# Handing over from the projections to attention: where the first swaps of rows are issued, when the last compressed rows are stored, what ScalarE waits for first, and how the choice of experts is dealt out

**Trace summary.** One profiled execution on the slowest core, in us unless ns is written; L12 is line 12 of the kernel. 1 busy time (PEld: TensorE's weight loads), 2 busy tenths in 40 slices (PEclk: granted clock), 3 DMA queues, 4 the chain that ended last, 5 costly groups with the idle time before them and its releaser, 6 DMA issues. The chain is left out here.

```text
span 3817.8 us, 77728 instructions
## 1 busy us (share of the span) xinstructions
PE 3723.3 (98%) x24340; PEld 2377.1 (62%) x24340; DVE 3382.2 (89%) x4656; ACT 2810.9 (74%) x4075; POOL 865.8 (23%) x796
## 2 busy tenths in 40 slices
PE   7969999999999999999999999999999999999999
PEld 5744444444444444444444444444499999999999
DVE  8869999999999999999999999999777777777799
ACT  5757787778787877877787878777766666666555
POOL 2205544520000000000000000000166666666500
PEclk9989999999999999999999999999999999999999
DMA  7954554544444444434444444443366666666697
GB/s 265 355 224 149 152 170 148 167 137 137 126 137 126 131 132 119 139 114 138 120 137 126 137 126 135 128 122 118 113 205 218 218 217 218 219 217 219 213 367 272
DMA packets 397300, 659.74 MB, mean 173 GB/s; under 512 B 140141, under 2 KB 288750, under 8 KB 361136
## 3 DMA queue, kind: packets, MB, share of 16 engines
q1 hardware_dynamic: 349984, 449.85, 38.0%
q0 software_dynamic: 45200, 208.52, 15.8%
q10 hardware_dynamic: 2048, 0.53, 0.1%
HBM read 453.07 MB, written 138.81 MB: 155 GB/s over the span
## 5 line engine op out<-in xcount | busy, mean ns | idle before, releaser
L1125 ACT ACTIVATE at_ex<-at_st 128x1024 f32<-128x1024 f32 x1024 | 1047.1, 1023 | 123.0 <-PE at_st L1280 103.6
L1293 PE MATMUL at_pv<-at_ex,at_v 128*64 128x512 f32 x4096 | 992.8, 606 | 0.0
L1148 ACT ACTIVATE at_fr<-at_fr 128x512 f32<-128x512 f32 x1024 | 600.0, 586 | 342.9 <-PE at_fr L1303 291.4
L975 DVE TENSOR_REDUCE at_mx<-at_fr 128x1 f32<-128x512 f32 x1024 | 704.1, 688 | 126.2 <-PE at_fr L1300 73.7
L986 DVE TENSOR_TENSOR at_sum<-at_sum,at_ex 128x1024 f32<-128x1024 f32 x512 | 624.9, 1220 | 12.3 <-ACT at_ex L1125 1.2
L1577 POOL DMA_INDIRECT seam_stage<-in_w,keep_widx x142 | 139.0, 979 | 1954.3 <-DVE at_rotk L951 1879.8
L1293 PEld LDWEIGHTS at_pv<-at_ex,at_v 128*64 128x64 f32 x4096 | 248.8, 136 | 509.3 <-issue 493.9
L1303 PE MATMUL at_fr<-at_kfar,at_qh 64*128 64x512 f32 x1024 | 466.7, 456 | 19.1 <-DVE at_mx L975 11.3
L1300 PE MATMUL at_fr<-at_kdif,at_qh 64*128 64x512 f32 x1024 | 471.8, 461 | 4.6 <-DVE at_mx L975 2.4
L1300 PEld LDWEIGHTS at_fr<-at_kdif,at_qh 64*128 64x128 f32 x1024 | 188.5, 184 | 418.9 <-issue 412.4
L1769 PE MATMUL ex_h<-ex_xT,ex_w 128*128 128x256 f32 x3408 | 423.3, 284 | 4.2 <-issue 4.2
(11 more groups left out here) (183 smaller groups left out, 5666.2 us busy)
## 6 DMA issues: line engine op xcount, KB each, us to landing
at_cq<-scr_c SPq DMA_DIRECT2D x62, 1024.0 KB, 6.2
at_ck<-scr_c SPq DMA_DIRECT2D x62, 1024.0 KB
scr_v<-pj_v SPq DMA_DIRECT2D x64, 512.0 KB, 6.9
at_swpq<-at_rawq SPq DMA_DIRECT2D x128, 256.0 KB
at_swpk<-at_rawk SPq DMA_DIRECT2D x128, 256.0 KB, 6.5
at_v<-scr_v SPq DMA_DIRECT2D x64, 512.0 KB, 6.9
mid_rec<-scr_rec SPq DMA_DIRECT2D x256, 128.0 KB
scr_o<-mid_oT SPq DMA_DIRECT2D x64, 512.0 KB, 4.2
```

Source lines behind the costliest of these rows:

```text
L975: e.reduce_max(mx[k // QB][:, h * QB + k % QB:h * QB + k % QB + 1], fr[h][:, :], AX.X).then_inc(s_tr[h], 1)
L1125: e.activation(ex[k][:, :, :], st[u % 2][:, :, :], ACT.Exp, scale=SCALE).then_inc(s_exp, 1)
L1148: e.activation(fr[h][:, :], fr[h][:, :], ACT.Relu).then_inc(s_pos[h], 1)
L1293: mm = e.matmul(pv[n][rows[h], :], v[i.u][:, kt, rows[h]], ex[kt][:, h, :], start=(kt == 0), stop=(kt == KT - 1))
```

**Starting point.**

| what | us |
|---|---|
| median of 3 runs | 3816.84 |
| the profiled execution's own time | 3819.37 |
| its span in the profile | 3817.8 |
| TensorE (PE) matmul busy | 3723.3 (98%) |
| VectorE (DVE) busy | 3382.2 (89%) |
| ScalarE (ACT) busy | 2810.9 (74%) |
| GpSimd (POOL) busy | 865.8 (23%) |

**Computes.**

```python
xn = layernorm(x)
# attention
h = layernorm(xn) * ln_scale + ln_bias
c_q, c_kv = h @ w_down_q.T, h @ w_down_kv.T        # compressed rows
q, k, v = c_q @ w_up_q.T, c_kv @ w_up_k.T, c_kv @ w_up_v.T   # 16 heads of 64
q, k = rope(q), rope(k)       # (e, o) -> (e*cos - o*sin, e*sin + o*cos)
s = softmax(q @ k.T / 8) @ v @ w_out.T + xn
# mixture of experts: 8 experts, the best 2 of each token, capacity 2561
logits = xn @ router_w.T
probs2, idx2 = top_k(softmax(logits), 2)
probs2 /= sum(probs2)
rank = cumsum(onehot(idx2)) - 1      # place of the token within its expert
keep = rank < capacity
g = silu(sum(probs2 * keep * ffn[idx2](xn)) + xn)
out = x + s * g
```

**Modification.** Five things change. The swaps of the first two pairs are issued by ScalarE, in its own queue, right behind the copies that they read, and no longer by SyncE. SyncE stores the last batch's compressed rows behind its third value tile, and no longer ahead of attention's prologue. ScalarE's first wait in attention is for the stored normalised rows alone and no longer for the stored compressed rows too. Half of the third pair's first query projection and its copy move into the fifth step (k = 4, and k = 5 for the copy) of the loop of maxima, and the store of the negated maxima moves behind that step's second gain. The choice of experts runs one piece in each of the first seven groups of the first body, and no longer two in each of the first four; ScalarE waits for its end in the second body.

```diff
@@ project_parts, sync and its waits
             batch(At(0, NBATCH - 2), first_loads)
-            compressed(last)
-            return lambda t: value(last, t)
-
-        def stored(e):
+            return lambda t: value(last, t), lambda: compressed(last)
+
+        def rows_stored(e):
             for s in s_xs:
                 e.wait_ge(s, 16 * (NBATCH // 2 + 1))
+
+        def stored(e):
+            rows_stored(e)
             for s in s_cs:
                 e.wait_ge(s, 32 * (NBATCH // 2 + 1))
@@ route_parts
+        def spread(e):
+            e.wait_ge(s_mul, 4)
@@ attend_parts, sync, prologue
-                swap_rows(At(0, 0), Q)
-                pj_value(0)
-                swap_rows(At(0, 0), K)
-                pj_value(1)
-                pj_value(2)
-                swap_rows(At(0, 1), Q)
-                pj_value(3)
-                swap_rows(At(0, 1), K)
-                for t in range(4, TB):
+                for t in range(TB):
                     pj_value(t)
+                    if t == 2:
+                        pj_compressed()
                 pj["stored"](e)
                 pj["values_stored"](e)
@@ attend_parts, vector, body
-                    if not prev and g < 4:
+                    if not prev and g < 7:
                         next(choice, None)
-                        next(choice, None)
-                    if not prev and g == 4:
+                    if not prev and g == 7:
                         for _ in choice:
                             pass
                         e.memset(ones[:, :], 1.0)
@@ attend_parts, scalar, prologue
-                pj["stored"](e)
+                def swap_rows(j, x):
+                    e.wait_ge(s_raw[x], j.n(2, 2))
+                    for o in range(2):
+                        e.dma_start(swp[x][o:P:2, :], raw[x][1 - o:P:2, :]).then_inc(s_swp[x], 16)
+
+                pj["rows_stored"](e)
                 copies(first, Q)
+                swap_rows(first, Q)
                 pj_value(0)
                 copies(first, K)
+                swap_rows(first, K)
                 pj_value(1)
                 pj_value(2)
                 high(first, Q)
                 copies(second, Q)
+                swap_rows(second, Q)
                 pj_value(3)
                 far_keys(first)
                 copies(second, K)
+                swap_rows(second, K)
                 pj_value(4)
                 pj_value(5)
                 for k in range(6):
@@
                     if k == 4:
                         negate(first, 0)
-                        e.wait_ge(s_init, 2)
-                        max_rows(first, 0)
+                    if k == 5:
+                        proj_copy(third, Q, 0, pv[1])
                     gain(first, k, 1, s_y)
                     if k == 0:
                         pj_value(7)
-                for n in range(NH2):
-                    proj_copy(third, Q, n, pv[1])
+                    if k == 4:
+                        e.wait_ge(s_init, 2)
+                        max_rows(first, 0)
+                proj_copy(third, Q, 1, pv[1])
@@ attend_parts, scalar, body
                     if g == 5 and not prev:
+                        rt["spread"](e)
+                    if g == 0 and isinstance(i.n(), int) and i.n() == 1:
                         rt["done"](e)
@@ attend_parts, tensor, prologue
                     if k in (1, 2):
                         next(choice)
-                e.wait_ge(s_raw[K], 4)
-                project(third, Q, 0, pv[1])
+                    if k == 4:
+                        e.wait_ge(s_raw[K], 4)
+                        project(third, Q, 0, pv[1])
                 e.wait_ge(s_raw[Q], 5)
                 project(third, Q, 1, pv[1])
```

More of the change, by code:

```diff
@@ L584, in project_parts @@
         return {"sync": sync, "gpsimd": gpsimd, "vector": vector, "scalar": scalar, "tensor": tensor, "early": early, "blanked": blanked,
-                "stored": stored, "values_stored": values_stored, "chosen": chosen, "emptied": emptied}
+                "rows_stored": rows_stored, "stored": stored, "values_stored": values_stored, "chosen": chosen, "emptied": emptied}
 def route_parts(nc, ctx, keep, pj):
@@ L699, in ranked @@
             e.wait_ge(s_done, 1)
+        def spread(e):
+            e.wait_ge(s_mul, 4)
         def done(e):
             e.wait_ge(s_done, 3)
-        return {"vector": vector, "scalar": scalar, "tensor": tensor, "ranked": ranked, "done": done}
+        return {"vector": vector, "scalar": scalar, "tensor": tensor, "ranked": ranked, "spread": spread, "done": done}
 def attend_parts(nc, ctx, below, bridge, io, scr, keep, pj, rt):
@@ L807, in fill_top, with sync @@
                 e.memset(top[u][:, :].bitcast(F32), 0.0)
-        def sync(e, pj_value, ex_sync):
+        def sync(e, pj_value, pj_compressed, ex_sync):
             def load_w(j, x):
@@ L1833, in _ @@
         def _(e):
-            value = pj["sync"](e, at["first_loads"])
-            at["sync"](e, value, {"slots": ex["slots"]})
+            value, compressed = pj["sync"](e, at["first_loads"])
+            at["sync"](e, value, compressed, {"slots": ex["slots"]})
             ex["sync"](e)
```

**Outcome.** Run time stayed within half a per cent, down by 0.21%.

The kernel after the change takes 3809.35 us, the median of 15 runs (3807.8 to 3812.31), against 3817.5 us (3815.62 to 3819.86, 15 runs) for the kernel before. The ratio is 0.9979 with a 95% interval of 0.9972 to 0.9985: 8 us less, between 5.7 and 10.7.

A forecast was written before the change was run, and what follows sets the result against it. It took TensorE to bound the steady pair loop, with VectorE close behind, and the change to act ahead of it. Terms: 15.7 - 2 - 3 = 11, plus 2 and 1, 14 us; 3816.8 - 14 = 3803 us, 3797 to 3811 in 8 of 10.

The forecast's parts named there:

- The copy starts 15.7 us earlier.: Hand-over from projections to attention: the narrowed wait lets ScalarE's first copy of query rows start near 208, about 15.7 us earlier.
- The swaps share full DMA engines: 2 us more.: Hand-over: swaps share full DMA engines with older stores, estimated to cost 2 us more per first landing.
- ScalarE's issues cost 3 us.: Hand-over: issuing four swaps costs ScalarE up to 7 us; about half falls into waits, so 3 us is charged.
- The projection moved into the loop brings 2 us.: After the first scores' maxima: one of two third-pair projections runs inside the loop of maxima, copy included, saving about 2 us.
- Dealing out the choice of experts brings 1 us.: First pair, limited by VectorE: the same operations over seven groups, not four, use three more groups' small idle, saving about 1 us.
- It all reaches the end.: All gains lie ahead of the steady pair loop that TensorE bounds, so the 14 us reach the end whole.
- The way to the other side: Hand-over: full DMA engines hold swaps until about 223 and 7 us of issues join ScalarE's path: 3824 us; chance of slower 0.02.

**Why the prediction was right or wrong.**

The prediction said 3803 us, 14 us less, from a wait that vanishes at the hand-over between projections and attention; the measured time is 3809.35 us, 8 us less (ratio 0.9979, 0.9972 to 0.9985). The direction and the place were right, and the time lies inside the stated range of 3797 to 3811 us, near its slow end; the sum was too large by about 6 us.

What follows is read from marks in the traces, counted from the same copy of the projection stage: ScalarE's first copy of the query rows, VectorE's first use of their swap, ScalarE's first operation on the scores whose row maxima are sought (the first gain), the first exponentials, and the fifth time that VectorE starts a new sum of exponentials, which is in the second pair. The lead is how much earlier than in the kernel before a mark comes. The prediction's terms make a lead of 15.7 us at the copy, 13.7 behind the swap, 11 at the first gain, 13 at the first exponentials and 14 at the second pair; measured were 16.0, 11.4, 9.2, 9.7 and 7.0 us. So its sum was too hopeful by 2.7 us at the swap, by 1.6 us on the projection and, the most, by 3.7 us behind the first exponentials; the issues ahead of the first gain cost 0.9 us less than it had.

**The main cause.** The gain comes from two parts together: ScalarE no longer waits for the last compressed rows to be stored, and SyncE stores them behind three value tiles, so that the swap of rows isn't queued behind 2 MB. With these two parts alone the kernel took 0.9980 (0.9971 to 0.9989) of the time before, as much as the whole change, and its lead at the second pair was 7.2 us against 7.0. The other three parts cancel out there: the projection in the loop brought 3.1 us, dealing out the choice took back 1.2 us and the swaps in ScalarE's queue 2.2 us. With the narrowed wait alone it took 0.9990 (0.9981 to 0.9999): the first copy came 16 us earlier, but the swap was used only 3.1 us earlier, as VectorE then waited 13.25 us for it. The order can't be had without the narrowed wait: the old wait holds ScalarE for the compressed rows, which SyncE would store only behind value tiles that ScalarE has yet to empty.

**"The copy starts 15.7 us earlier."** Right: 223.46 to 206.98, and 16.0 us counted from the same mark.

**"The swaps share full DMA engines: 2 us more."** Too small, and the largest error ahead of the first exponentials. The lead fell from 16.0 us at the copy to 11.4 us at the first swap's use: 4.7 us. With the value stores of the batch before cut from 4 MB to 0.25 MB, the wait for the swap fell from 4.94 to 0.47 us and the first exponentials came 4.7 us earlier. The trace of the kernel before had shown the DMA share of 1.03 in 210:220; what was outstanding there was not priced. The Trainium skill, page "DMA: Bandwidth & Descriptors", section "Issuing engines are not separate DMA queues", says that DMAs started by different engines "run on the same 16 DMA engines and interleave with each other"; the trace agrees, as the query swaps in ScalarE's own queue still took 7.1 us (median) from issue to landing beside SyncE's stores, and 4.7 us once the value stores were light. The same section says that several issuing engines save only the issuing time. Here the measurement decides otherwise: in ScalarE's queue the first swap was used 3.4 us earlier than in SyncE's, where older stores stood ahead of it.

**"ScalarE's issues cost 3 us."** About right up to the first gain (the lead fell by another 2.15 us, from 11.4 to 9.2), but the cost went on in the loop behind it. The price of 1.81 us for two issues was read from two of 2 KB; those of 256 KB took 1.81 to 1.97 us. With the swaps back in SyncE's queue and all else kept, the first exponentials came 2.0 us earlier although the swap came 3.4 us later; between two kernels that both had the choice of experts as before, they came 1.0 us earlier. The issues keep ScalarE from emptying TensorE's banks: each of its first three pairs of issues held such a copy back by 1.94 to 2.10 us, and TensorE waited 1.16 us for one ahead of 227.98. Its granted clock reads 0.50 in 225:230, the lower of its two levels, 1.2 GHz (0.69 without the issues), and 0.60 in 230:235 (1.00 without), and six matmuls of a value tile take 2.93 us where without the issues they took 1.63 us at the higher level. Without the issues the clock fell as well, earlier, after TensorE had idled 6.45 us for the late swap, but it was back by 229. That the low clock carries part of the 2.0 us is argued from these rows; no run separates it from ScalarE's time. The Trainium skill, page "TensorE: Matmul & The Clock Gate", Part 1, puts it as "the default state is throttled, and activity releases the throttle"; these rows agree, as the clock fell after TensorE idled or was busy in bursts and rose again with steady work.

**"The projection moved into the loop brings 2 us."** Right as a mechanism: added to the wait and the order it brought the first exponentials 2.8 us forward. In the whole change the stretch from first gain to first exponentials shrank only from 27.36 to 26.92 us; with the swaps back in SyncE's queue it took 24.31 us, so the issues on ScalarE cost the rest.

**"Dealing out the choice of experts brings 1 us."** This step failed. From the first exponentials to the second pair the kernel took 52.2 us before and 54.9 us after, 2.7 us more where 1 us less was forecast. Two pairs of kernels differ in the choice alone: with the swaps in SyncE's queue that stretch was 1.3 us longer when the choice was dealt out (53.4 to 54.7 us), and with the swaps in ScalarE's queue it was the same (54.85 and 54.90 us). So dealing out brought nothing in either. Whether it cost 1.3 us isn't shown: five kernels with the choice as before took 51.8 to 54.9 us there. The argument was that VectorE's extra work would use the small idle of three more groups. VectorE stayed the limit, busy 6.39 of 6.70 us in 279.9:286.6, and TensorE idled in more of the groups: 1.3, 2.5 and 1.7 us in three of them (268.1:274.1, 279.9:286.6, 292.6:299.0), where before it was 1.8 and 3.6 us in two (272.4:279.1, 279.1:287.4). The drops of its clock weren't removed but fell on other groups, one of them without any piece of the choice. Busy time by stretch (us; TensorE, its weight loads, VectorE, ScalarE, GpSimd with the number of instructions; granted clock, DMA share, GB/s) shows that group in the kernel after,

```profile
299.00:305.60 6.60, 6.60 (x36) 2.56 (x36) 4.32 (x8) 3.28 (x6) 1.79 (x2) 0.75 0.90 277
```

and the same group in the kernel before:

```profile
308.10:313.00 4.90, 4.90 (x36) 2.24 (x32) 4.15 (x7) 3.23 (x6) 2.25 (x5) 1.00 0.77 176
```

The same 36 matmuls take 6.60 us of TensorE at a granted clock of 0.75 and 4.90 us at 1.00. What the 2.7 us are made of stays open: the narrowed wait and the order of the stores alone, with the choice as before, already took 53.7 us there, and no run isolated why.

**"It all reaches the end."** Right within the spread between executions: the steady loop was unchanged (TensorE busy 498.17 us of 500, 498.56 before), and a lead of 7.0 us at the second pair stands beside 6.7 us at the end, counted from the same mark (spans of 3810.7 and 3817.8 us). In the five other full kernels the lead at the end differed from the one at the second pair by up to 1.8 us.

**The way to the other side** had the swaps land no earlier than about 223, for 3824 us. Neither half came true here: the first swap was used at 215.76. With the wait narrowed alone the swap was as late as that (used at 224.44), in SyncE's queue and so without the issues on ScalarE, and that kernel was no slower than the one before (0.9990).

What the times themselves can't tell: the effects of the projection, the choice and the swaps' queue are 1 to 3 us, and the intervals of the kernels with and without them overlap. They rest on one trace of each kernel, in two pairs of kernels for the choice and for the queue, and in one for the projection.

**What to carry to other kernels.**

When a wait ends with the landing of a store, ask what the next transfer on the path queues behind; removing the wait without moving the store mostly moved it to the engine behind (15.93 us on ScalarE became 13.25 us on VectorE). Where the DMA share reads 1.0, price a new transfer by what is outstanding ahead of it, and price its issue by what the issuing engine would have done in that time, above all where that engine empties TensorE's banks. Spreading extra VectorE work over more groups of a loop that VectorE nearly bounds can save no more than the idle in those groups, and here it saved nothing that a trace shows. Try the parts of a change one by one: here two of five gave the whole gain, and the kernel that had neither the dealt-out choice nor the swaps in ScalarE's queue was no slower than the whole (0.9974, 0.9965 to 0.9983).

**What was not expected of the hardware.**

Two DMA issues of 256 KB on ScalarE took 1.81 to 1.97 us while the DMA engines were full. In the kernel with light value stores the first two pairs took 1.38 and 1.12 us (share 0.49 in 205:210 and 0.70 in 210:212), and the next two 1.88 and 1.89 us, when the engines were full again (1.06 in 216:218, 1.00 in 220:222): these issues take longer when the engines are backed up. And a faster start can go with a lower clock of TensorE: the kernel after, with a swap used 3.4 us sooner than the same kernel with its swaps in SyncE's queue, had a granted clock of 0.50 and 0.60 in 225:230 and 230:235, where the other had 0.69 and 1.00.
